# Embeddings as a stream of two fields per step, and sixteen chunks of the first tile's dense layer during its gather

## What was changed

The embedding buffer becomes a ring of ten chunks of two fields. Per step POOL gathers one chunk, two steps ahead of the step in which TensorE transposes it (`GAP`), after it has waited for the chunk that it gathered in the step before and has done that step's shuffle or `lin`. TensorE transposes one chunk per step into a spare part of the bank `Ob`, ScalarE evacuates it in the next step. The dense layer takes one chunk per step. For the first tile the transposes go to the two `X` banks in turn, and sixteen of its dense chunks run in the loop that transposes it. The wait for the second tile's gather ahead of the first step is gone. Left out of the diff below are the names and counts of semaphores and the second half of ScalarE's and TensorE's edits that only follow them.

```diff
+    ER = 10
...
-    L1_AT = (NB + 1) // 2
-    H1T_AT = NU - 3
-    L1_STEPS = H1T_AT - L1_AT
-    L1_TWICE = FC - L1_STEPS
+    L1_STEPS = FC - 1
+    H1T_AT = L1_STEPS
     L2_AT = H1T_AT + 1
+
+
+
+    GAP = 2
+
+    def chunk_step(t, n):
+        return (t - 1) * NU + n - 3 if t > 1 else n + 1
+
+    def chunk_at(s):
+
+        t, n = ((s + 3) // NU + 1, (s + 3) % NU) if s > FC else (1, s - 1)
+        return (t, n) if 0 < t < TILES and 0 <= n < FC else None
+
+    def shuffle_step(t, k):
+        return max(chunk_step(t, BK * k + BK - 1) + 1, (t - 1) * NU + UL + 1 + k)
...
-        idx_t = sb("idx_t", [128, F], I32)
-
-        emb = sb("emb", [128, F * D])
+        idx_t = sb("idx_t", [128, 2, F], I32)
+
+        emb = sb("emb", [128, ER, 2 * D])
...
+        def landed(t, n):
+
+            done = sum(16 * min(2, F - 2 * m) for m in range(n % ER, n + 1, ER))
+            return t * sum(16 * min(2, F - 2 * m) for m in range(n % ER, FC, ER)) + done
+
+        def chunk_count(t, n):
+
+            return (t - 1) * FC + n + 1
...
-            def gather(t):
-                for f in range(F):
-                    done = gathered if t else first_gathered[f // (2 * BK)]
+            def gather(t, n):
+
+                if n == 0:
+                    nc.gpsimd.tensor_copy(idx_t[:, t % 2, :], idx_in[:, t, :]).then_inc(idx_copied, 1)
+                    pool.wait_ge(idx_copied, t + 1)
+                before = t * FC + n - ER
+                if 0 <= before < FC:
+                    pool.wait_ge(first_tr_ps, before // BK + 1)
+                elif before >= FC:
+                    pool.wait_ge(tr_ps, before - FC + 1)
+                for f in range(2 * n, min(2 * n + 2, F)):
                     nc.gpsimd.indirect_dma_start(
-                        out=emb[:, f * D:(f + 1) * D], out_offset=None, in_=table,
-                        in_offset=bass.IndirectOffsetOnAxis(ap=idx_t[:, f:f + 1], axis=0),
-                    ).then_inc(done, 16)
-
-            def gather_for(t):
-                at_least(pool, tr_ps, t * NB)
-                if t > 1:
-                    pool.wait_ge(shuffled, t * NB * 4)
-                nc.gpsimd.tensor_copy(idx_t[:], idx_in[:, t, :]).then_inc(idx_copied, 1)
-                pool.wait_ge(idx_copied, t + 1)
-                gather(t)
-
-            def shuffle_for(t):
-                for k in range(NB):
-                    pool.wait_ge(embT_ready, t * NB + k + 1)
-                    if k == 0:
-                        at_least(pool, red_done, (t - 1) * UL)
-                        pool.wait_ge(sv_ps, 2 * ((t - 1) * NU + UL))
-                        pool.wait_ge(xl_ready, (t - 1) * NU + UL)
-                    for e in range(2):
-                        for odd in range(2):
-                            at_least(pool, shuffled, t * NB * 4 + k * 4 + e * 2 + odd)
-                            shuffle(nc.gpsimd, t, k, e, odd).then_inc(shuffled, 1)
+                        out=emb[:, n % ER, f % 2 * D:(f % 2 + 1) * D], out_offset=None, in_=table,
+                        in_offset=bass.IndirectOffsetOnAxis(ap=idx_t[:, t % 2, f:f + 1], axis=0),
+                    ).then_inc(gathered[n % ER], 16)
+
+            def shuffle_for(t, k):
+                pool.wait_ge(embT_ready, (t - 1) * FC + BK * (k + 1))
+                pool.wait_ge(sv_ps, 2 * ((t - 1) * NU + UL))
+                pool.wait_ge(xl_ready, (t - 1) * NU + UL)
+                for e in range(2):
+                    for odd in range(2):
+                        pool.wait_ge(shuffled, t * NB * 4 + k * 4 + e * 2 + odd)
+                        shuffle(nc.gpsimd, t, k, e, odd).then_inc(shuffled, 1)
+                pool.wait_ge(shuffled, t * NB * 4 + k * 4 + 4)
 
             def lin(t, k):
 
                 n_steps = (t * UL + k) * FOLDS
                 pool.wait_ge(x_new, t * NU + (L - 1) * UL + k + 1)
-                pool.wait_ge(shuffled, min(t + 2, TILES) * NB * 4)
-                at_least(pool, red_done, t * UL + k)
                 prod = xs[:, L, k * C:(k + 1) * C].rearrange("p (n f) -> p n f", f=F)
                 nc.gpsimd.tensor_tensor(prod, prod, wl[:, None, :].to_broadcast([128, UP, F]),
                                         ALU.mult).then_inc(lin_step, 1)
@@ -296,18 +317,30 @@
                         a, b = a.rearrange("p n o -> p (n o)"), b.rearrange("p n o -> p (n o)")
                     nc.gpsimd.tensor_tensor(dst, a, b, ALU.add).then_inc(red_done if n == 2 else lin_step, 1)
                     n, done = half, done + 1
+                pool.wait_ge(red_done, t * UL + k + 1)
 
             pool.wait_ge(idx_ready, 1)
-            gather_for(0)
-            gather_for(1)
-            for t in range(TILES):
-                if t + 1 < TILES:
-                    shuffle_for(t + 1)
-                if t + 2 < TILES:
-                    gather_for(t + 2)
-                for k in range(UL):
-                    if t < TILES - 1 or k < UL - 1:
-                        lin(t, k)
+            for n in range(FC):
+                gather(0, n)
+            for s in range(TOTAL):
+                t, ts = tile_step(s)
+                at_least(pool, sv_ps, 2 * s)
+                if s == 0:
+                    pool.wait_ge(first_tr_ps, NB)
+                for ahead in range(s - 1 + GAP if s > 1 else 0, s + GAP if s else 0):
+                    if chunk_at(ahead):
+                        pool.wait_ge(gathered[chunk_at(ahead)[1] % ER], landed(*chunk_at(ahead)))
+                for k in range(NB):
+                    if t + 1 < TILES and s == shuffle_step(t + 1, k):
+                        shuffle_for(t + 1, k)
+                unit = s - NEW_AT - 1
+                if unit >= 0 and layer_of(unit) == L - 1:
+                    lin(unit // NU, unit % UL)
+                for ahead in range(s + GAP if s else 0, s + GAP + 1):
+                    if chunk_at(ahead):
+                        gather(*chunk_at(ahead))
+            for unit in range(TOTAL - NEW_AT - 1, TOTAL - 1):
+                lin(unit // NU, unit % UL)
...
-            def embedding(t, k):
-
+            def first_embedding(k):
+
+                at_least(pe, first_embT, k - 1)
                 for c in range(BK):
                     n = k * BK + c
                     w = LASTW if n == FC - 1 else 128
-                    last = nc.tensor.transpose(Mb[0:w, c * 128:(c + 1) * 128], emb[:, n * 128:n * 128 + w], ident[:])
-                last.then_inc(tr_ps, 1)
-
-            def next_embedding(t, k):
-                if k == 0:
-                    pe.wait_ge(gathered, (t + 1) * 16 * F)
-                    at_least(pe, h2_ready, t)
-                pe.wait_ge(embT_ready, (t + 1) * NB + k)
-                embedding(t + 1, k)
+                    pe.wait_ge(gathered[n % ER], landed(0, n))
+                    last = nc.tensor.transpose(XB[k % 2][0:w, c * 128:(c + 1) * 128], emb[:, n % ER, 0:w], ident[:])
+                last.then_inc(first_tr_ps, 1)
+
+            def embedding(t, n):
+
+                w = LASTW if n == FC - 1 else 128
+                pe.wait_ge(gathered[n % ER], landed(t, n))
+                at_least(pe, embT_ready, chunk_count(t, n) - 1)
+                nc.tensor.transpose(Ob[0:w, EAT:EAT + TB], emb[:, n % ER, 0:w], ident[:]).then_inc(tr_ps, 1)
+
+            def first_layer(t, n):
+
+                w = LASTW if n == FC - 1 else 128
+                return nc.tensor.matmul(Mb[:], embT[0:w, t % 2, n, :], w1[0:w, n, :], start=(n == 0), stop=(n == FC - 1))
 
             def dense(t, s):
 
-                if s < L1_AT:
-                    k = min(2 * s + 1, NB - 1)
-                    if t + 1 < TILES:
-                        next_embedding(t, k)
-                elif s < H1T_AT:
-                    i = s - L1_AT
-                    if i == 0:
-                        if t + 1 < TILES:
-                            pe.wait_ge(embT_ready, (t + 2) * NB)
+                if s < L1_STEPS:
+                    if s == 0:
                         at_least(pe, h2_ready, t)
-                    for n in ([2 * i, 2 * i + 1] if i < L1_TWICE else [i + L1_TWICE]):
-                        w = LASTW if n == FC - 1 else 128
-                        last = nc.tensor.matmul(Mb[:], embT[0:w, t % 2, n, :], w1[0:w, n, :],
-                                                start=(n == 0), stop=(n == FC - 1))
-                    if s == H1T_AT - 1:
-                        last.then_inc(l1_ps, 1)
+                    if t == 0:
+                        chunks = [FC - BK + s] if s < BK else []
+                    else:
+                        chunks = [0, 1] if s == 0 else [s + 1]
+                    for n in chunks:
+                        last = first_layer(t, n)
+                        if n == FC - 1:
+                            last.then_inc(l1_ps, 1)
                 elif s == H1T_AT:
                     pe.wait_ge(h1_ready, t + 1)
                     for c in range(KC):
```

(54 more changed lines are left out.)

## The program it belongs to

```python
embed_x = emb_table[X + offsets[None, :]]          # 2048 x 39 x 64
att = embed_x
for i in range(3):                                 # q, k, v, softmax over fields, + x @ Wr, relu
    att = _mhsa(att, WQ[i], WK[i], WV[i], WR[i])
att_output = relu(att.reshape(B, FLAT) @ Wlin)
h = embed_x.reshape(B, FLAT)
h = relu(h @ W1 + b1)
h = relu(h @ W2 + b2)
dnn_output = relu(h @ W3 + b3)
return sigmoid(att_output + dnn_output)
```

## Baseline

| | before |
|---|---|
| median of 3 runs | 2070.47 us |
| the profiled execution, its span | 2070.83 us, 2069.0 us |
| PE busy | 1945.4 us (94%) |
| DVE busy | 1786.2 us (86%) |
| ACT busy | 1220.3 us (59%) |
| POOL busy | 1265.8 us (61%) |
| PE busy from 340 to 2030 us (1690 us) | 1676.57 us |
| dense layer's chunk matmuls on PE (L360, 640) | 322.9 us |
| fold matmuls, copies, gathers on POOL: L297, L239, L254 | 265.8, 225.5, 607.8 us |
| mean granted TensorE clock | 0.997 |

### Its profile

How to read it: one execution, slowest core, us unless ns; L and a number is a source line. 1 busy time by engine, 2 the same in 40 slices (tenths; PEclk the granted TensorE clock), 3 DMA queues, 4 the chain that set the end, 5 groups by cost and what they waited for, 6 DMA issues and landing times.

```text
span 2069.0 us, 104047 instructions
## 1 busy us (share of the span) xinstructions
PE 1945.4 (94%) x44640; PEld 1621.5 (78%) x44640; DVE 1786.2 (86%) x3943; ACT 1220.3 (59%) x3187; POOL 1265.8 (61%) x1838
## 2 busy tenths in 40 slices
PE   1089999999999999999999999999999999999998
PEld 0078888888888888888888888888888888888887
DVE  2079999989999898989999899999999999899997
ACT  0056666656665665666556665666656665666665
POOL 7717667474875757577574757847576684752404
PEclk9999999999999999999999999999999999999998
DMA  5101011010111101011010101101010110100000
GB/s 154 24 18 38 25 30 32 21 43 19 35 28 27 36 19 43 19 35 29 25 38 19 41 23 32 31 23 40 19 41 22 31 32 23 41 19 21 19 20 16
DMA packets 67570, 64.66 MB, mean 31 GB/s; under 512 B 23768, under 2 KB 54504, under 8 KB 67112
## 3 DMA queue, kind: packets, MB, share of 16 engines
q1 hardware_dynamic: 47144, 37.52, 6.3%
q0 software_dynamic: 19968, 20.49, 5.2%
HBM read 27.24 MB, written 0.01 MB: 13 GB/s over the span
## 4 chain that ended last, share of the span: by engine, by line
PE 84%; DVE 6%; POOL 4%; issue 4%; ACT 2%; DMA 0%; ACTq 0%; DVEq 0%
PE SV L398 18%; PE Ob L415 14%; PE Mb L360 13%; PE X L384 12%; PE X L377 8%; PE X L378 5%; PE X L379 5%; POOL emb L254 4%; PE Ob L377 2%; PE Ob L378 2%; PE Ob L379 2%; DVE sd L576 1%; DVE mx L570 1%; DVE den L582 1%; PE Mb L372 1%
## 5 line engine op out<-in xcount | busy, mean ns | idle before, releaser
L254 POOL DMA_INDIRECT emb<-L_rec_emb_table,idx_t x624 | 607.8, 974 | 205.7 <-issue 201.4
L491 ACT ACTIVATE xs<-Ob 128x312 f32<-128x312 f32 x384 | 165.9, 432 | 523.5 <-PE Ob L415 523.5
L398 PE MATMUL SV<-yv,xs 64*39 64x142 f32 x12288 | 453.4, 285 | 1.1 <-DVE sd L576 1.0
L239 POOL COPY xs<-embT 64x256 f32<-64x256 f32 x300 | 225.5, 752 | 369.9 <-PE SV L398 348.4
L582 DVE TENSOR_REDUCE den<-pe_sb 103x16 f32<-103x624 f32 x384 | 308.4, 803 | 141.6 <-ACT pe_sb L507 125.6
L570 DVE TENSOR_REDUCE mx<-SV 103x8 f32<-103x312 f32 x768 | 363.2, 473 | 59.1 <-PE SV L398 59.1
L398 PEld LDWEIGHTS SV<-yv,xs 64*39 64x39 f32 x12288 | 342.2, 112 | 41.4 <-DVE sd L576 2.0
L576 DVE TENSOR_TENSOR sd<-SV,mx 103x312 f32<-103x312 f32 x768 | 362.2, 472 | 0.0
L415 PEld LDWEIGHTS Ob<-pt,v_sb 39*32 39x32 f32 x12288 | 273.7, 106 | 105.5 <-issue 96.2
L498 ACT COPY yv<-X 128x312 f32<-128x312 f32 x768 | 306.4, 424 | 82.2 <-PE X L379 81.9
L384 PE MATMUL X<-ident,pn 103*103 103x103 f32 x3072 | 341.7, 254 | 0.2 <-DVE pn L587 0.2
(11 more groups left out here) (71 smaller groups left out, 2607.2 us busy)
## 6 DMA issues: line engine op xcount, KB each, us to landing
v_x<-v_sb SPq DMA_DIRECT2D x768, 39.0 KB
emb<-L_rec_emb_table,idx_t POOLq DMA_INDIRECT x624, 2.6
w<-L_rec_W SPq DMA_DIRECT2D x1, 4864.0 KB, 17.4
w<-L_rec_W SPq DMA_DIRECT2D x1, 512.0 KB, 14.7
idx_in<-r_X SPq DMA_DIRECT2D x1, 312.0 KB, 4.0
b_b<-L_rec_b SPq DMA_DIRECT2D x1, 256.0 KB, 12.9
w<-L_rec_W SPq DMA_DIRECT2D x1, 128.0 KB, 17.8
b_b<-L_rec_b SPq DMA_DIRECT2D x1, 128.0 KB, 10.2
```

What stands on the lines that cost most here:

```text
L254: nc.gpsimd.indirect_dma_start(out=emb[:, f * D:(f + 1) * D], out_offset=None, in_=table, in_offset=bass.IndirectOffsetOnAxis(ap=idx_t[:, ...
L398: last = nc.tensor.matmul(SV[64 * b:64 * b + F, at:at + YR], x_pair(u, e, p), yv[64 * e:64 * e + D, l, p, :], start=True, stop=True, skip_ ...
```

## Forecast, written ahead of the run

The prediction took TensorE to bound the kernel: 2070 - 44 (start) - 8 (dense chunks) + 252 (14 tiles at 18 us of waits for POOL) = 2270 us, between 2180 and 2345, with 0.85 for slower.

## Timing with the edit

New time over old: 1.160, so slower.

The changed kernel takes 2400.47 us (median of 9 runs, 2389.74 to 2410.23) where the kernel before took 2069.68 us: a ratio of 1.160, 95% interval 1.158 to 1.163, or 331 us more. The profiled execution took 2391.28 us, its span is 2389.4 us. The forecast was 2270 us, slower by 200.

What follows compares the result with a forecast made beforehand.

Steps and rivals of the forecast that it cites:

- The start: Before step 0, TensorE's 50.70 us wait for the second tile's gather goes: 44 us gained, plus 8 from sixteen dense chunks.
- The `lin` steps: Eight steps per tile with `lin` and gather cost POOL 8.0 us against TensorE's 5.05; TensorE waits some 16 us.
- The shuffle steps: Steps with shuffles cost 7.5 us of POOL and come before the lead is regained: about 2 us more per tile.
- The landing wait: On POOL, a gather lands 2.6 us after issue, 1.65 after POOL is through; POOL waits before the next step's work.
- The other side: POOL's work overlaps more, the lead of two steps covers it, only gains remain: about 2018 us; chance of faster 0.13.

## Review

### Why the prediction was right in direction and too small

The main cause of the measured 331 us is POOL's pace beside the stream of gathers. A chunk is gathered only two steps ahead, POOL waits for each gather to land before the next step's work, and its steps with `lin` or shuffles are then longer than TensorE's 5.05 us (7.75 us with `lin`, about 7.5 with shuffles), so TensorE waits for chunks that are not there. The steps with `lin` lost 247.7 us by this, those with shuffles 119.6. With `lin` and the later shuffles nearly emptied, and all else of the change kept, the kernel took 2017.4 us: faster than before by 2.4%.

**The start: right.** The forecast was that the wait for the second tile's gather goes and steps begin 44 us earlier, and that moving sixteen dense chunks gives 8 us. The first reciprocal came 48.6 us earlier. The first 20 steps were 5.9 us shorter in the run with `lin` and the later shuffles nearly emptied; in the changed kernel itself they were 1.1 us longer.

**The `lin` steps: right, a little small.** The forecast was 8.0 us of POOL per such step, eight in a row per tile, the lead of two steps used up, 16 us lost in each of 14 windows: 224 us. The trace shows 7.75 us per step over five steps of one window (7.9 in the mean of all) and 247.7 us lost, 17.7 per window. With `lin` cut to one addition this loss went to -4.3 us, and the kernel to 2116.7 us.

**The shuffle steps: the step that failed.** The forecast gave them about 2 us per tile, 28 us in all, on the ground that they come before the lead is regained; they cost 119.6 us, 8.5 per tile. That is 92 of the 119 us by which the trace's span exceeds the forecast. The price of one such step was right: forecast 7.5 us, and in the trace of the changed kernel two of them begin 7.6 us apart. Four such steps and the two gather-only ones among them took POOL 40.3 us in the mean, 10.0 us more than six steps of TensorE. To lose only 2 of these 10 us, the lead would have had to cover 8. What it covered was mis-sized. Read as the time by which a chunk has landed ahead of its transpose, the lead was 6.3 us where the `lin` steps begin, 0.1 us while TensorE waited for each chunk, and 2.1 us at the first step with shuffles; 10.0 less 2.1 is 7.9, near the 8.5 measured. It hardly came back because a gather-only step is only a little shorter than TensorE's. By the forecast's prices (2.5 us for two gathers, 1.65 for the landing) it would take 4.15 us and give POOL back 0.9 us. Measured, it took 4.87 us in the mean, which gives back 0.2: the 0.75 us from a landing until the next gather begins were not in the forecast. With `lin` cut to one addition 4.3 us of the lead were there, and the shuffle steps still lost 93.7 us; with the later shuffles nearly emptied too, TensorE's wait for chunks fell from 267 to 5.5 us.

**The landing wait counts: right, its own price not separated.** The forecast took 2.6 us from issue to landing from the kernel before, 1.65 of it after POOL is through with the gather; the gather-only steps of the changed kernel show 1.76 for the latter. The Trainium skill, DMA: Bandwidth & Descriptors, section "Anatomy of one DMA — SWDGE (gpsimd) path", has a fixed 2.0 us per DMA, mostly completion, plus bytes over 436 GB/s; for 128 x 256 bytes that is an estimate of 2.1 us. The 2.3 us at least and 2.6 in the median that the trace of the kernel before shows are somewhat above it. With two chunks gathered every second step, and so half of these waits, the kernel took 2189.7 us, 211 us less; a part of that is the longer lead of every second chunk. A lead of six steps instead of two, with all waits kept, gave 2265.0 us: the lead can put off a shortage of POOL time but not fill it.

**The other side: the strongest case against was priced right but did not occur.** It had POOL's work covered by the lead and a time of about 2018 us. That is the 2017.4 us of the run with POOL's work cut; with POOL's work whole the lead of two steps covers nothing like it.

**TensorE's lower clock: not what sets the pace.** TensorE's busy time rose by 120 us, and its waits before the chunk transposes sum to only 267 of the 367 us lost in the two kinds of steps; the rest is matmuls that run at the lower clock. But from step 20 to step 14 of the next tile POOL never waited for TensorE in the changed kernel: in all 266 of these steps the gather before landed after TensorE had ended the scores that POOL also waits for, by at least 0.56 us, and POOL's work of the step began right behind the landing (`lin` and shuffles 0.1 us after it, gathers 0.75, once 1.05). So POOL's own pace made these stretches as long as they were, and a slower matmul in them only shortened the wait behind it.

**What stays open.** Why a gather begins only 0.75 us after the landing that it waits for, where `lin` begins 0.1 us after it, and how much of the loss a kernel without the landing wait ahead of `lin` and of gathers would keep.

### What to carry to other kernels

Splitting a bulk transfer into a stream is paid by the engine that issues it: count, for each step, its own work, its issues and the wait for the landing, and compare that sum with the step of the engine that bounds the kernel, not the averages over a tile. A short lead covers a burst only if the quiet steps ahead of it are clearly shorter than the bound engine's step; if they are nearly as long, a late engine stays late and a later burst is paid almost in full. Read the lead that is really there (how long the data has landed when it is used), not the number of steps. Taking a transfer off the start is worth keeping apart from streaming the rest: here the first gave about 50 us and the second took over 360.

### What the hardware showed unexpectedly

The mean granted clock of TensorE fell from 0.997 to 0.946 in the changed kernel, where TensorE waits up to 5.5 us for a chunk, and was back at 0.995 in the run whose waits were gone (POOL's folds and shuffles cut). Two transposes of the changed kernel show it in the timeline:

```profile
784.00 0.27 PE L379 MATMUL Ob<-ident,emb 128*128 128x128 f32 x1
791.42 0.45 PE L379 MATMUL Ob<-ident,emb 128*128 128x128 f32 x1 [2.25 <-issue]
```

The same operation takes 0.27 us, or 0.45 us right behind a wait of 2.25 us. In windows around them (us, busy time of PE, PEld, DVE, ACT, POOL with counts, granted clock, DMA share, GB/s) the granted clock is 1.00 at the first and 0.50 at the second; of the two 10-us windows before them, the one where POOL keeps up has 1.00, and the one with a wait of 3.00 us for a chunk has 0.71:

```profile
760.00:770.00 10.00, 10.00 (x251) 9.02 (x252) 9.58 (x22) 6.51 (x19) 6.41 (x12) 1.00 0.11 26
770.00:780.00 10.00, 7.00 (x146) 6.02 (x134) 7.33 (x17) 4.03 (x12) 6.43 (x14) 0.71 0.11 26
781.00:791.00 10.00, 8.17 (x160) 5.92 (x150) 7.21 (x17) 5.46 (x16) 6.03 (x10) 1.00 0.13 32
791.30:794.60 3.30, 3.18 (x24) 2.97 (x28) 0.15 (x1) 0.84 (x2) 2.55 (x7) 0.50 0.00 0
```

The clock records of this trace have the levels 0.5 and 1.0 alone, 1.2 and 2.4 GHz, so a window with a mean of 0.71 ran in part at each. The Trainium skill, TensorE: Matmul & The Clock Gate, section "Part 1: The HAM clock gate (the "warmup" mystery)", names these two levels and says that activity releases the throttle; the trace agrees.
